# Second LayerNorm of an attention and mixture-of-experts kernel: two GpSimd passes become one VectorE operation, one step later

**Profile.** The page is one execution under the profiler, slowest core; times in us unless marked ns, Lnnn a source line. Parts: engine busy times, 40 slices in busy tenths (PEclk is TensorE's granted clock), DMA queues, the critical chain, the costliest instruction groups (busy, mean ns, idle before and its releaser), DMA issues.

```text
span 806.1 us, 15712 instructions
## 1 busy us (share of the span) xinstructions
PE 686.0 (85%) x5635; PEld 652.7 (81%) x5636; DVE 584.2 (72%) x1174; ACT 395.5 (49%) x901; POOL 446.5 (55%) x483
## 2 busy tenths in 40 slices
PE   4899999999999703499999999999999999999400
PEld 2689999999999602399999998999999999999400
DVE  4689898988887599376655668878687665855178
ACT  2345555555555322244444557555564554644174
POOL 5844654654653246645455457877568455532466
PEclk9789999999999755599999999999999999999855
DMA  9401101101110150114434435655454343322374
GB/s 285 150 14 40 41 27 41 41 27 40 41 39 29 54 162 1 48 48 89 97 54 93 95 54 116 110 116 111 107 107 76 86 106 54 55 28 27 40 248 169
DMA packets 55332, 63.85 MB, mean 79 GB/s; under 512 B 9296, under 2 KB 50512, under 8 KB 55120
## 3 DMA queue, kind: packets, MB, share of 16 engines
q0 software_dynamic: 15360, 21.31, 16.5%
q1 hardware_dynamic: 34784, 40.96, 15.6%
q10 hardware_dynamic: 5104, 0.44, 0.5%
HBM read 38.96 MB, written 23.72 MB: 78 GB/s over the span
## 4 chain that ended last, share of the span: by engine, by line
PE 79%; DVE 9%; DMA 4%; POOL 3%; issue 2%; ACT 1%; SPq 0%; DVEq 0%; POOLq 0%; ACTq 0%
PE banks L771 17%; PE banks L773 17%; PE banks L772 17%; PE banks L884 8%; PE banks L870 6%; PE banks L858 5%; PE banks L992 2%; DMA sum_rows<-y_sb,slot_ids 2%; PE banks L942 2%; POOL oh_id L544 2%; DVE z L1449 1%; PE banks L897 1%; DMA wq_sb<-in_wqT 1%; PE banks L801 1%; PE banks L932 1%
## 5 line engine op out<-in xcount | busy, mean ns | idle before, releaser
L522 POOL DMA_INDIRECT sum_rows<-y_sb,slot_ids x80 | 130.6, 1633 | 163.3 <-ACT y_sb L720 131.4
L730 ACT ACTIVATE hraw<-banks,b_now 128x256 f32<-128x256 f32 x320 | 132.4, 476 | 93.0 <-PE banks L773 92.2
L771 PE MATMUL banks<-xT_hi,w_hi 128*128 128x256 f32 x560 | 161.5, 288 | 0.0
L773 PE MATMUL banks<-xT_hi,w_lo 128*128 128x256 f32 x560 | 158.5, 283 | 0.0
L772 PE MATMUL banks<-xT_lo,w_hi 128*128 128x256 f32 x560 | 158.3, 283 | 0.0
L771 PE MATMUL banks<-w_hi,h_hi 128*128 128x256 f32 x528 | 148.9, 282 | 2.1 <-issue 1.1
L772 PE MATMUL banks<-w_lo,h_hi 128*128 128x256 f32 x528 | 148.6, 281 | 0.0
L773 PE MATMUL banks<-w_hi,h_lo 128*128 128x256 f32 x528 | 148.4, 281 | 0.0
L1395 DVE TENSOR_TENSOR h_lo<-hraw,h_hi 128x512 fp32r<-128x512 f32 x160 | 115.8, 724 | 5.5
L1393 DVE CAST h_hi<-hraw 128x512 fp32r<-128x512 f32 x160 | 78.8, 492 | 47.8 <-ACT hraw L730 47.3
L772 PEld LDWEIGHTS banks<-xT_lo,w_hi 128*128 128x128 f32 x560 | 106.3, 190 | 0.0
(11 more groups left out here) (192 smaller groups left out, 1461.8 us busy)
## 6 DMA issues: line engine op xcount, KB each, us to landing
w1raw<-in_w1T SPq DMA_DIRECT2D x8, 1024.0 KB, 6.5
w2raw<-in_w SPq DMA_DIRECT2D x8, 1024.0 KB, 6.4
xn_rows<-xn SPq DMA_DIRECT2D x32, 128.0 KB, 1.7
sum_rows<-xn SPq DMA_DIRECT2D x32, 128.0 KB, 1.8
out<-z SPq DMA_DIRECT2D x16, 256.0 KB, 2.2
res<-sum_rows SPq DMA_DIRECT2D x7, 512.0 KB, 7.8
X<-in_x SPq DMA_DIRECT2D x2, 1280.0 KB, 13.8
xg<-xn_rows,slot_ids POOLq DMA_INDIRECT x80, 3.7
```

Source lines behind the costliest of these rows:

```text
L522: g.indirect_dma_start(sum_rows, bass.IndirectOffsetOnAxis(ap=slot_ids[:, st, 1, q:q + 1], axis=0), y_sb[:, u, q, :], None, bounds_check=N ...
L730: a.activation(hraw[:, j // 2, j % 2, :], banks[:, j // 2, (j % 2) * 256:(j % 2 + 1) * 256], ACT.Silu, bias=b1_now[:, (c // SPE) % 2, j:j ...
L771: t_.matmul(o, a_hi, b_hi, start=first, stop=False)
L773: return t_.matmul(o, a_lo, b_hi, start=False, stop=last)
```

**Starting point.**

| what | before |
|---|---|
| median of 3 runs | 807.95 us (806.92 to 809.54) |
| the profiled execution, its own time | 807.8 us |
| span of its profile | 806.1 us |
| TensorE busy over the span | 686.0 us (85%) |
| VectorE busy | 584.2 us (72%) |
| GpSimd busy | 446.5 us (55%) |
| ScalarE busy | 395.5 us (49%) |
| from 140 to 160 us: TensorE, VectorE, ScalarE, GpSimd | 20.00, 18.73, 10.66, 12.32 us of 20.00 |
| from 220 to 240 us: the same | 20.00, 15.70, 11.42, 11.67 us |

**Computes.**

```python
x = x + attention(layernorm(x), ctx)          # biases on all projections
h = layernorm(x)                              # xn2 in the kernel: (x - mean) / sqrt(var + eps)
scores = softmax(h @ wg)                      # the router reads h
gates, idx = top_k(scores, 2)
y = sum(gates * expert[idx](h))               # the experts read h
x = x + layernorm(h + y) * gamma + beta       # and the end reads it again
```

**Modification.** GpSimd still makes rstd2 of tile t - 2 in step t. It no longer subtracts the mean and multiplies by rstd2 in two passes there. VectorE does both in one `tensor_scalar`, for tile t - 3 in step t, after `valsT_lo` and ahead of `shift(1)`, and it takes over the waits of the two passes.

```diff
@@ gpsimd, step(i, u)
                     g.tensor_tensor(rstd2[:, u:u + 1], var2[:, u:u + 1], minus_half[:, 0:1], ALU.pow)\
                         .then_inc(sem("rstd2_made"), 1)
-                    wait(pool, sem("xn2T_done"), t - 3)
-                    wait(pool, xn_stored[u], 32 * (i - 1))
-                    centre(xn2[:, u, :], t - 2, mv2[:, u, 0:1], "xn2_centred")
-                    pool.wait_ge(sem("rstd2_made"), t - 1)
-                    pool.wait_ge(sem("xn2_centred"), t - 1)
-                    scale(xn2[:, u, :], rstd2[:, u:u + 1], "xn2_made")
@@ vector, step(i, u)
                     v.tensor_tensor(valsT_lo[:].rearrange("p c q -> p (c q)"), banks[:, TR, 0:256],
                                     valsT_hi[:].rearrange("p c q -> p (c q)").bitcast(f32), ALU.subtract)\
                         .then_inc(sem("valsT_lo_made"), 1)
+                if within(t - 3, NT):
+                    dve.wait_ge(sem("rstd2_made"), t - 2)
+                    wait(dve, sem("xn2T_done"), t - 4)
+                    wait(dve, xn_stored[1 - u], 32 * ((t - 3) // 2))
+                    v.tensor_scalar(xn2[:, 1 - u, :], X[:, t - 3, :], mv2[:, 1 - u, 0:1], rstd2[:, 1 - u:2 - u],
+                                    ALU.subtract, ALU.mult).then_inc(sem("xn2_made"), 1)
                 shift(1)
```

More of the change, by code:

```diff
@@ L218, in xattn_moe_kernel @@
             "cleared half_made tail_consts ident_made masks_made zero_made v_ones_made k_lo_made route_consts "
-            "rstd1_made x_biased rstd2_made xn1_centred xn2_centred xn2_made column_made b1_copied w_lo_made beta_added rstd3_made z_scaled "
+            "rstd1_made x_biased rstd2_made xn1_centred xn2_made column_made b1_copied w_lo_made beta_added rstd3_made z_scaled "
             "key_rows_made kT_made w_hi_ready v_hi_made xn1T_hi_made q_hi_made pT_made probs_made valsT_hi_made xn2T_made logits_made router_exp row_made "
```

**Predicted.** TensorE was taken as the limit in the attention stage, delayed only through VectorE. Even steps (3.2 us) and the later router start (1.15 us) summed to +4.4 us, giving 812.2 us, range 808.2 to 815.5.

**After the run.** The kernel now needs 0.59% more time.

| what | before | after |
|---|---|---|
| first comparison, median | 806.92 us (5 runs, 805.37 to 809.54) | 812.27 us (5 runs, 808.89 to 813.71) |
| its ratio | | 1.0059 (95% interval 1.0036 to 1.0083) |
| second comparison, median | 808.18 us (35 runs, 804.58 to 811.93) | 809.93 us (12 runs, 808.09 to 813.42) |
| its ratio | | 1.0025 (95% interval 1.0004 to 1.0046) |
| profiled execution | 807.8 us, span 806.1 us | 808.89 us, span 807.2 us |

The kernel is slower, by 0.25% in the larger comparison and 0.59% in the first. GpSimd lost 39 us of work and VectorE gained 6 us, and neither number tells what it cost. In the result's own trace the new operation is line L1212. Lines between the semaphores' list and VectorE's step have moved up by six (L897 is L891, L942 is L936), and lines behind the new operation stand where they were. This is that line: its durations, and who waited.

A forecast was written before the change was run, and what follows sets the result against it.

The forecast's parts named there:

- the sum behind it: Whole kernel: 3.2 us from the even attention steps and 1.15 us at the router, together given as +4.4 us.
- taking work off GpSimd cannot shorten a step: Attention stage: TensorE is the limit, busy all 20.00 us from 140 to 160 us, so less GpSimd work gains nothing.
- the even steps are full: Attention, even steps 4 to 26: VectorE has about 0.08 us reserve, vals stalls TensorE about 0.27 us each, 3.2 us.
- odd steps absorb theirs: Attention, odd steps: the new VectorE operation should fit where VectorE waits for q_hi before L1121, adding nothing.
- the rival reading: In the odd-steps run: each moved tile costs the same share, so half the loss, +2.4 us; no chance given.
- the router starts 1.15 us late: End of attention: VectorE waits for the last tile's rstd2, works 0.40 us, starts the router's top two 1.15 us later.
- The feared way out: No slowdown, 806.5 us: even steps' delay dies out, and router operations meeting the w_lo pass elsewhere regain the 1.15 us.

**Why the time was met and the sum behind it was not.**

**The main cause.** The slowdown is VectorE's. In the attention stage TensorE sets the pace, and VectorE has almost no reserve in steps 4 to 27. The added operation (0.40 us, 0.33 us back to back) delays two results that TensorE waits for: vals, the attention output of one tile, in each even step, and x2, the residual sum, in the odd steps in which VectorE also spreads the keys. The 28 steps from 5 to 33 took 207.45 us before and 208.70 and 208.79 us in two traces after. With the new operation added and GpSimd's two passes kept they took 209.83 us, so the loss does not come from what GpSimd no longer does. At the end of the stage the last tile's operation stands ahead of the router and waits for GpSimd's rstd2, which costs 1.0 us; moving that tile alone gave these 1.0 us and none in the steps. Together 1.3 + 1.0 = 2.3 us, or 0.28%. The 12 runs of the second comparison gave 0.25% (0.04% to 0.46%).

**That taking work off GpSimd cannot shorten a step: true for TensorE, but it is worth something to VectorE.** No pair of steps got shorter for TensorE. But with fewer GpSimd passes the spreading of the keys on VectorE fell from 1.24 to 1.07 us, and each of the five steps with it took about 0.14 us less than with the passes kept, 0.7 us in all. The prediction took GpSimd's work as off the path, and priced this at nothing. The Trainium skill, "SBUF — State Buffer", section "Who interferes with whom", states that a VectorE instruction with two SBUF inputs contends with a GpSimd instruction that reads SBUF. The spreading of the keys is of that kind, and its times agree: 1.25 us where the GpSimd pass in which it began had 0.59 us to go, 1.07 us at 0.41 us, 0.93 us at 0.28 us.

**That the even steps are full, and delay vals by 0.27 us each, 3.2 us in all: the mechanism held, and the size failed.** This is the step of the sum that was mis-sized. VectorE's reserve was taken as 0.08 us, from the gap between the end of var2, its last operation in the even step, and the reciprocal ahead of vals. It was 0.18 us: the two starts lay 0.26 us apart and lie 0.08 us apart now, as the second operation can start before the first has ended. The operation itself takes 0.33 us (0.35 us in the sum), which leaves 0.15 us, and TensorE had about 0.02 us to spare (its load began 0.07 us after the end of vals, and 0.05 us now). From vals of an even step to vals of the next it is 6.97 us, where it was 6.85 us, so 0.12 us late, not 0.27 us. In pairs without keys the next step gives 0.06 to 0.12 us of it back, as VectorE idled there before (8.03 to 7.97 us in steps 21 to 25). With the operation in even steps alone the whole stretch lost 0.56 us.

**That odd steps absorb theirs, as VectorE waits there for the queries' high part q_hi: true without keys, false with them.** In steps 7 and 13, without keys, VectorE waited for q_hi for 1.15 and 1.14 us before, and there the operation fits. In steps 5, 9, 11 and 15 the spreading of the keys took about 1.24 us and left no wait at all. Of the steps with keys only step 17 had such a wait, of 0.43 us, as the spreading took 0.79 us there. With the operation in odd steps alone the 28 steps took 207.42 us, nothing lost, and the rival reading, that each moved tile costs its share, falls with it. But that was no absorbing: the spreading of the keys got 0.31 us shorter (1.24 to 0.93 us), as less was left of the GpSimd pass that it met, and this paid for the 0.33 us in four of the five steps; in step 17 it was the wait of 0.43 us that did. In the whole change it got only 0.17 us shorter in the four, and the five odd steps with keys became 0.07 to 0.11 us longer, because x2 comes late for the router's product. In the changed kernel TensorE waits there:

```profile
160.68 0.41 DVE L1231 TENSOR_TENSOR X<-banks,X 128x256 f32<-128x256 f32 x1
160.89 0.72 ACT L640 ACTIVATE probs<-probs 128x616 f32<-128x616 f32 x1
161.21 0.52 PEld L936 LDWEIGHTS banks<-wg_sb,xn2T 128*128 128x128 f32 x4 [0.20 <-ACT xn2T L657]
```

The bracket names xn2T, which had ended at 161.00 us; x2 ended at 161.09 us, 0.12 us ahead of the load, and is what came last. All steps together, even and odd, lost 1.3 us where 3.2 us stood in the sum.

**That the router starts 1.15 us late: held.** From the start of the last var2 to the router's first operation it is 1.13 us, where it was 0.08 us, so 1.05 us late. Counted from vals of step 33 it is 1.0 us. Nothing behind it gave it back: from there to the first product of the experts it is 61.64 us before and 61.70 us after.

**The time.** 812.2 us was forecast, and 812.27 us measured; that they agree so well is chance. The sum was 4.4 us, what the traces hold is 2.3 us, and three of the five runs of the changed kernel in the first comparison had a low clock (0.914), where this kernel and the one before are both slower. Twelve later runs gave 809.93 us, 1.75 us above the kernel before beside them, still within the range of 808.2 to 815.5 us. The feared way out, that the router's small operations, which take 2.05 and 2.26 us beside a long GpSimd pass, would meet that pass at another place, did not come: the first two of them took 2.06 and 2.26 us.

**What to carry to other kernels.**

On an engine that is nearly full, measure the reserve as the distance between the starts of its operations in the tightest step, against the same distance where nothing holds them, and look at every step of a kind before relying on an idle time that one of them shows. A first added operation may cost little (1.3 us here in the steps) and a second one several times as much (10.2 us, of which 3.2 us went with a lower clock in three steps). Where a kernel variant loses nothing, look for what paid: here, with the operation in odd steps alone, another operation got shorter by nearly as much as the new one takes (0.31 and 0.33 us). At the end of a stage look at what the engine does next: an operation harmless in every step stood ahead of the router, with a wait for another engine, and cost 1.0 us for one tile.

**What the runs showed beyond that.**

VectorE's operations can slow down beside GpSimd's, also one with a single wide input: the tensor_scalar of 404 ns took 696 ns beside a GpSimd pass at the router's head where the passes were kept, and up to 839 ns when it was done twice. It is a matter of which began first, too. The spreading of the keys took 0.79 us plus what was left of the pass in which it began, less 0.13 us, in every trace in which 0.27 to 0.59 us were left. Where it began ahead of the pass or at most 0.01 us behind its start, it took 0.79 us, and the GpSimd pass 1.0 to 1.3 us in place of 0.61 us. In the kernel before, starts 0.01 us apart in place of 0.02 us decided which of the engines lost.

The granted clock moves the time of one kernel by more than this change does: six runs of the kernel before at 0.913 to 0.915 took 809.79 to 811.93 us, and eleven at 0.920 or above 804.58 to 808.18 us. In the stretch from 40 to 50 us, the kernel before (first fence) and the changed kernel's second trace (next fence):

```profile
40.00:50.00 10.00, 8.79 (x51) 7.97 (x51) 7.33 (x19) 3.94 (x8) 0.00 (x1) 0.66 0.00 1
```
```profile
40.00:50.00 10.00, 8.55 (x74) 7.08 (x73) 8.78 (x22) 5.53 (x12) 1.40 (x3) 1.00 0.00 1
```

At 0.66 the step from vals 2 to vals 3 took 9.25 us, at 1.00 it took 6.65 us. The traces of VectorE's operation added, of the last tile alone and of the operation twice showed 9.2 us too, the other four 6.65 us. Whether GpSimd's passes have a part in it is open: one or two traces of each kernel do not tell, and it wasn't tried.

The clock also acts behind the router. From the first product of the experts to the end it took 466.7 us in the one trace of the kernel before, and 468.1 to 469.4 us in the seven others, among them the one with odd steps only, whose median time was no longer than before. The half clock reached 2.3 us into the experts' products there, and 4.0 to 5.3 us in the seven others, which by an estimate (half the rate for up to 3.0 us longer) is worth up to 1.5 us. Whether that comes with the change or by chance is open.
